# A layer of causal attention and LoRA-FFN on one core: FFN2 with W2 as weight, the residual kept in blocks of 32 tokens, and each diagonal mask in two instructions

## The edit

FFN2 turns its operands round: a block of W2 is the weight and the GELU output is moved, 512 tokens at a time, 24 passes for each of 2 feature halves and 2 token halves. The result is features by tokens. DVE transposes it in blocks of 32 (`add_ffn`) and adds it to `acc`, which now lies in blocks of 32 tokens by 32 features. In this layout the evacuated O is added directly (`evac_o`), since a group now holds every other head of 8 (`heads_of`); `o_dram`, `o_tok` and the special end go. `acc` is loaded and stored in pieces of 128 B, four DMAs each. The stacks of a group come in six DMAs. `BETWEEN` is gone and the table of pieces is new. The first tile of the first burst of a sequence stands in pair 0 (not in the first sequence), `EARLY` is 4 and 2, `gelu` has four buffers, `evac_o` in a pair with a burst comes behind it, W2 is split in two halves (pairs 17 and 0), W1 in pair 13 instead of 12. Each mask is two instructions, each of two heads behind their own exponential. In the last pair FFN2 stands ahead of the product with V.

```diff
-BETWEEN = {
-    2: [("ffn2", 0, 0, 0, 12, 0)],
-    11: [("ffn2", 1, 0, 0, 12, 0)],
+BEHIND = {
+    0: [("ffn1", 0, 0, 1)],
+    1: [("ffn1", 0, 1, MT)],
+    2: [("ffn2", 0, 0, 0, 7)],
...
+    5: [("ffn2", 0, 0, 21, 24), ("ffn2", 0, 1, 0, 4)],
+    6: [("ffn2", 0, 1, 4, 9), ("xn", 0)],
...
+    9: [("ffn2", 0, 1, 19, 24), ("xn", 3)],
+    10: [("ffn1", 1, 0, MT)],
+    11: [("ffn2", 1, 0, 0, 7)],
...
+    17: [("ffn2", 1, 1, 18, 24)],
 }
+FIRST = {**BEHIND, 0: [], 1: [("ffn1", 0, 0, MT)]}
+BURSTS = (1, 10)
+EARLY = (4, 2)
+GELUS = 4
+def heads_of(g):
+    return slice(2 * GH * (g // 2) + g % 2, 2 * GH * (g // 2 + 1), 2)
...
+        acc = sb("acc", [P, 2, DT, S // VW, VW])
...
             def load_acc(b):
-                sp.dma_start(acc[:, b % 2, :, :], x[b, :, :].rearrange("(t p) d -> p t d", p=P)).then_inc(acc_in, 16)
+                for j in range(QUARTERS):
+                    sp.dma_start(acc[VW * j:VW * (j + 1), b % 2, :, :, :],
+                                 x[b, :, :].rearrange("(a r) (t j c) -> j r t a c", r=VW, t=DT, j=QUARTERS)[j])\
+                      .then_inc(acc_in, 16)
...
-                pool.wait_ge(exp_done, 2 * slot + 2)
-                for _, _, _, at, diagonal in columns(slot % NS):
-                    if diagonal:
-                        blk = probs[:, slot % RING, :, at:at + P]
+                for half in range(2):
+                    pool.wait_ge(exp_done, 2 * slot + half + 1)
+                    for _, _, _, at, diagonal in columns(slot % NS):
+                        if diagonal:
+                            blk = probs[:, slot % RING, 2 * half:2 * half + 2, at:at + P]
...
-                passes = [(gg, w, m) for m in range(MT) for gg, w in ((g_hi, w2_hi), (g_hi, w2_lo), (g_lo, w2_hi))]
+                passes = [(gg, w, m) for m in range(MT) for gg, w in ((g_hi, w2_hi), (g_lo, w2_hi), (g_hi, w2_lo))]
                 for n in range(first, until):
                     gg, w, m = passes[n]
-                    last = pe.matmul(work[:, bank, 0:D], gg[:, m, tok], w[:, m, :],
+                    last = pe.matmul(work[:, bank, :], w[:, m, cols], gg[:, m, :],
...
+                part = acc[:, b % 2, g // 2, BANK // VW * half:BANK // VW * (half + 1), HD * (g % 2):HD * (g % 2 + 1)]
+                dve.tensor_tensor(part, part, o_norm[:, :, :], ALU.add).then_inc(o_added, 1)
...
+            def add_ffn(b, c, t):
+                bank, _, end = USE["ffn2", b, c, t]
                 dve.wait_ge(work_ready, end + 1)
+                dve.transpose(o_sb[:, :], work[:, bank, :]).then_inc(work_free[bank], 1)
+                evacuated("ffn2", b, c, t)
+                part = acc[:, b % 2, t, CHUNK // VW * c:CHUNK // VW * (c + 1), :]
+                dve.tensor_tensor(part, part, o_sb[:, :].rearrange("p (a c) -> p a c", c=VW), ALU.add)\
+                   .then_inc(ffn_added, 1)
```

More of the change, by code:

```diff
@@ L105 @@
+BURSTS = (1, 10)
+FFN2_PASSES = 3 * MT
+LN_STATS, LN_RSTD, LN_APPLY, ADD_B2 = 2, 3, (3, 4), (5, 7)
+SCALE_ODD, ADD_M1, SPLIT_XT, SPLIT_M1, ADD_M2, COPY_V, SPLIT_M2 = 10, 10, 11, 13, 15, 16, (17, 0)
 PIECES = 4
 XT_USES = 4
[L108 to L117, removed]
+EARLY = (4, 2)
@@ L120, in _uses, with early_before, work_of @@
+GELUS = 4
+def early_before(b, c):
+    return sum(EARLY) * b + sum(EARLY[:c])
+def work_of(b, p):
+    for what, *arg in (BEHIND if b else FIRST)[p]:
+        if what != "xn" or b + 1 < B:
+            yield what, b + (what == "xn"), *arg
+def heads_of(g):
+    return slice(2 * GH * (g // 2) + g % 2, 2 * GH * (g // 2 + 1), 2)
 def _uses():
     pieces = [("xn", 0, u) for u in range(XT_USES)]
[L124 to L127, removed]
@@ L128, in _uses @@
-    bank, had, end = {}, [0, 0], {}
[L129 to L137, removed]
+    for b in range(B):
+        for p in range(PAIRS):
+            for what, of, *key in work_of(b, p):
+                if what == "ffn1":
+                    pieces += [(what, of, key[0], m) for m in range(*key[1:])]
+                elif what == "xn" or key[3] == FFN2_PASSES:
+                    pieces.append((what, of, *key[:2]))
@@ L138, in _uses @@
+    bank, had, end = {}, [0, 0], {}
+    for piece in pieces:
+        what, b, *key = piece
+        at = sum(key) % 2 if what == "ffn1" else key[1] if what == "ffn2" else key[0] % 2 if b == 0 else 0
+        bank[piece] = at, had[at]
+        had[at] += 1
+        end[piece] = len(end)
     return {piece: (*bank[piece], end[piece]) for piece in bank}
 USE = _uses()
-assert len(USE) == XT_USES * B + B * (2 * MT + 2 * TB)
-STACK_DMAS = 1 + GH // 2
+assert len(USE) == XT_USES * B + B * (2 * MT + 2 * DT)
@@ L606, in scale_odd, with split_pieces @@
                 link(dve.tensor_scalar(odd[:, :, :], rows, scale_sb[:, 0:1], None, ALU.mult))
-            def split_pieces(hi, lo, full, done):
-                n = hi.shape[1] // PIECES
-                pieces = [slice(n * i, n * (i + 1)) for i in range(PIECES)]
+            def split_pieces(hi, lo, full, done, count=PIECES):
+                n = hi.shape[1] // count
+                pieces = [slice(n * i, n * (i + 1)) for i in range(count)]
                 for cols in pieces:
@@ L702, in add_ffn @@
[L702 to L710 removed]
+                link(dve.tensor_tensor(o_norm[:, :, :], o_t[:, :, 0:HD],
+                                       rden[:, :, :].broadcast_to([P, BANK // VW, HD]), ALU.mult))
@@ L771, in _ @@
                                 split_pair(of, 0)
[L772 to L779 removed]
+                    if b == 0 and p == BURSTS[0]:
+                        for t in range(DT):
+                            add_b2(0, t)
+                    if p in BURSTS or end:
+                        evac_slots()
                     if more:
+                        if p == BURSTS[1]:
+                            split_pair(b + 1, 1)
                         if p == LN_STATS:
```

314 lines of the change are left out of this document (120 added, 194 removed), and 22 rows, old and new, of the table BEHIND.

## What the kernel has to compute

```
xn  = layernorm(x)                                    # (8, 1024, 256)
w   = softmax(causal(q @ k^T / 4)),  q = k = v = xn per head
att = w @ v
m1  = even[:4] x odd[:4]   -> (8, 1024, 256)          # outer products of tokens 1..16 of xn
m2  = even[4:] x odd[4:]   -> (8, 256, 1024)
h   = gelu(xn @ (W1 + scale*m1)^T + b1)               # exact gelu
out = x + att + h @ (W2 + scale*m2)^T + b2
```

## The kernel as it stood

| | us |
|---|---|
| median of 3 runs | 925.1 |
| lowest and highest | 924.62 and 926.16 |
| profiled execution, time | 923.95 |
| profiled execution, span | 922.2 |
| PE busy in it | 855.3 (93%) |
| ACT busy | 686.3 (74%) |
| DVE busy | 641.6 (70%) |
| POOL busy | 198.2 (21%) |
| granted TensorE clock, mean | 0.996 of full |

### Profiler output for the unedited kernel

How to read it: one execution, slowest core, us unless ns; L and a number is a source line. 1 busy time by engine, 2 the same in 40 slices (tenths; PEclk the granted TensorE clock), 3 DMA queues, 4 the chain that set the end, 5 groups by cost and what they waited for, 6 DMA issues and landing times.

```text
span 922.2 us, 17555 instructions
## 1 busy us (share of the span) xinstructions
PE 855.3 (93%) x7044; PEld 483.4 (52%) x7044; DVE 641.6 (70%) x1293; ACT 686.3 (74%) x737; POOL 198.2 (21%) x264
## 2 busy tenths in 40 slices
PE   1689999999999999999999999999999999999997
PEld 1255644656455464555646465455645556465564
DVE  7877687767877497765967768677687758772242
ACT  0558788787777777788777877878787787778875
POOL 1102122121322212122121322212123121312211
PEclk9989999999999999999999999999999999999999
DMA  4936256371573625545354635536266461542203
GB/s 133 319 114 193 71 171 195 107 208 22 163 215 116 178 75 160 161 138 155 105 170 121 173 120 170 190 75 197 56 175 193 141 175 61 128 120 75 62 3 97
DMA packets 210033, 126.92 MB, mean 138 GB/s; under 512 B 137056, under 2 KB 178208, under 8 KB 208928
## 3 DMA queue, kind: packets, MB, share of 16 engines
q1 hardware_dynamic: 209952, 125.80, 46.8%
HBM read 83.89 MB, written 41.88 MB: 136 GB/s over the span
## 4 chain that ended last, share of the span: by engine, by line
PE 61%; DVE 24%; ACT 9%; POOL 2%; issue 2%; DMA 2%; SPq 0%; DVEq 0%; ACTq 0%
PE o_ps L470 19%; PE work L485 17%; PE work L498 13%; PE scores L450 11%; ACT probs L402 8%; DVE w_lo L616 4%; DVE w_hi L613 3%; DVE xn L577 3%; DVE w L634 2%; DVE stats L558 2%; POOL probs L394 2%; PE work L510 2%; DVE xt_lo L616 1%; DVE o_sb L668 1%; DVE acc L706 1%
## 5 line engine op out<-in xcount | busy, mean ns | idle before, releaser
L402 ACT ACTIVATE probs<-scores 128x1024 f32<-128x1024 f32 x576 | 555.6, 1024 | 148.8 <-PE scores L450 148.6
L394 POOL TENSOR_SCALAR_AFFINE_SELECT probs<-probs 128x512 f32<-128x512 f32 x256 | 195.6, 781 | 713.2 <-ACT probs L402 713.2
L470 PE MATMUL o_ps<-probs,v_ones 128*32 128x512 f32 (+3 forms) x3072 | 283.9, 494 | 10.9 <-POOL probs L394 4.8
L450 PE MATMUL scores<-q_stack,k_stack 64*128 64x512 f16 (+3 forms) x1536 | 186.7, 331 | 20.3 <-ACT probs L402 11.9
L470 PEld LDWEIGHTS o_ps<-probs,v_ones 128*32 128x32 f32 x3072 | 82.3, 109 | 145.2 <-issue 109.4
L498 PE MATMUL work<-w_hi,g_hi 128*128 128x256 f32 x512 | 155.9, 304 | 0.0
L498 PE MATMUL work<-w_lo,g_hi 128*128 128x256 f32 x512 | 146.1, 285 | 0.0
L498 PE MATMUL work<-w_hi,g_lo 128*128 128x256 f32 x512 | 145.8, 285 | 0.0
L450 PEld LDWEIGHTS scores<-q_stack,k_stack 64*128 64x128 f16 x1536 | 52.2, 94 | 153.9 <-ACT probs L402 102.5
L498 PEld LDWEIGHTS work<-w_hi,g_hi 128*128 128x128 f32 x512 | 96.9, 189 | 44.3 <-issue 41.3
L485 PE MATMUL work<-xt_hi,w_hi 128*128 128x512 f32 x256 | 105.1, 410 | 14.8 <-DVE gelu L713 14.7
(11 more groups left out here) (49 smaller groups left out, 591.4 us busy)
## 6 DMA issues: line engine op xcount, KB each, us to landing
q_stack<-q_dram SPq DMA_DIRECT2D x32, 512.0 KB, 4.9
k_stack<-k_dram SPq DMA_DIRECT2D x64, 256.0 KB, 5.1
q_dram<-xt_pair SPq DMA_DIRECT2D x30, 512.0 KB, 4.8
xn<-x SPq DMA_DIRECT2D x16, 512.0 KB, 5.4
w<-w1t SPq DMA_DIRECT2D x8, 1024.0 KB, 8.8
even<-even_dram SPq DMA_DIRECT2D x8, 1024.0 KB, 5.3
xt_w<-w2t SPq DMA_DIRECT2D x8, 1024.0 KB, 5.8
acc<-x SPq DMA_DIRECT2D x8, 1024.0 KB, 6.8
```

The costliest lines, as they stand in the source:

```text
L394: pool.affine_select(out=blk, in_=blk, compare_op=ALU.is_ge, fill=0.0, base=0, pattern=[[0, GH], [1, P]], channel_multiplier=-1).then_inc( ...
L402: act.activation(probs[:, slot % RING, 2 * half:2 * half + 2, :].rearrange("p h q -> p (h q)"), scores[:, half, :], ACT.Exp, scale=EXP_SCA ...
L450: last = pe.matmul(scores[:, half, h * BANK + at:h * BANK + at + n], k_stack[rows, g % 2, half, kb * P:(kb + 1) * P], q_stack[rows, g % 2, ...
L470: last = pe.matmul(o_ps[VW * j:VW * (j + 1), half, q0 % BANK:q0 % BANK + n], v_ones[:, kb, GH * g + j, :], probs[:, slot % RING, j, at:at ...
```

## Forecast, written ahead of the run

PE and ACT were taken to limit a pair equally at 4.61 us. Sequences 1 to 6 at -3.25 each, the last -3.1, the first +0.95 and the end +1.3 gave -20.35, so 905 us, range 893 to 918.

## On the chip

Change in run time: -3.3%.

The changed kernel takes 894.53 us (median of 4 runs, 894.16 to 894.79), the one before 924.86 on the same chip: 30.3 us less, ratio 0.967 (95% interval 0.9653 to 0.9687). 905 was forecast, with a range of 893 to 918. The sign and the places were right; a third of the gain was missing from the sum.

A forecast was written before the change was run, and what follows sets the result against it.

The forecast's parts named there:

- The frame: Pair of score slots: PE alone or ACT in turn with PE both give 4.61 us; filler beyond 1.63 lengthens it.
- FFN2 turns, +2.3: Twelve pairs a sequence: long 512-column passes replace short ones, +0.19 us each, +2.3 us a sequence (last sequence +1.5).
- Between, 0: Pairs 2 and 11: taking out 12 FFN2 passes each gains 0, as ACT's chain behind a burst takes 6.7 us anyway.
- First burst, -2.85: First FFN1 burst: 12.75 us becomes 9.9, one tile moved to pair 0 and the 1.28 us wait for DVE gone.
- Masks, -1.3: POOL's masks behind the second exponential: splitting them cuts PE's waits, 1.3 us a sequence, between 0.6 and 2.4.
- Two small waits, -0.35 and -0.45: PE's DVE waits: xn transposed in pairs 6 to 9, -0.35; O evacuated before W1's split, -0.45 us a sequence.
- Second burst, -0.6: Pair 10: the transposition of xn leaves it, 0.58 us in the chain; nothing taken for four GELU buffers.
- DVE's added work and small rows, 0: At most 7 us more DVE work a sequence, covered by waits; 128 B residual and output rows land in time: 0.
- a sign of being wrong: The forecast is wrong if FFN2 in pair 2 waits for g_split, DVE stands at the residual, or PE sits before a burst.
- its upper bound of 9.4: Residual load: 8192 packets of 128 B take at least 4.7 us, 9.4 if time went by bytes; room 9.
- Start +1.0, end +1.3: Start: larger, more numerous stack DMAs, +1.0 us (bounds -1.5 and +4); end: three more store issues, +1.3 (0 and 3).

## Review

### Why the prediction was right, and where it was short

- **The frame held.** A pair is 4.61 us by two limits, filler to 1.6 us is free (pair 0 without filler 4.60) and beyond it counts one for one (4.75 with 1.81).
- **FFN2 turns, +2.3: mis-sized, 1.7 measured.** Seven passes took 1.81 us as forecast. I added to 4.61 the difference of the filler alone, but the scores behind them take 0.54 where behind 12 short ones they took 0.58: +0.14 a pair, not +0.19.
- **Between, 0: right.** Leaving the 12 passes out shortens pairs 2 and 11 by 0.2 us each and pair 3 by 0.45, and pair 14 takes 0.7 back: 0.1 us a sequence is left. That the change's own pairs 2 and 11 stay at 6.23 to 6.25 is part of it: the longer turn and scores of 0.54 fill the 0.2.
- **First burst, -2.85: right (-2.81), with one cause too many.** The tile in pair 0 is 1.4 of it. The wait of 1.3 goes by the tile or by DVE's new order, either alone; beyond it the new order is worth 3.3 us in all, mostly through POOL's masks. Four copies are worth 5.4.
- **Masks, -1.3: the size near enough, the cause wrong.** Pairs 3 and 10 lost about 0.45 and 0.65. I gave it to the smaller masks; in the changed kernel whole masks do as well, since the adds of the reloaded O and of b2 no longer stand beside them. That each of them held the masks is shown for b2 by moving it. For the reloaded O in pair 3 (1.43 us of add at 396.73 beside 2.20 of masks at 396.45) no run moves it by itself; the run without the 12 passes, where the masks precede it, has them at 1.22 and the pair at 4.61.
- **Two small waits, -0.35 and -0.45: too small.** Pair 5 lost 0.45. Pair 14 lost 1.05, and this is the largest missing piece: I divided the 3.5 us over 4 records by eight sequences. The pair's own length, 5.68, was in the trace and said 1.07 in each of the first seven (and nothing in the last, where the sum took 0.45 as well); the wait itself is 0.86, and what else lengthens the turn was not followed.
- **Second burst, -0.6: too small.** With the masks' 0.66 the pair lost 1.41. Of the other 0.75 the transposition is 0.41 (from its first start to that of the burst; the 0.58 of the earlier trace rows overlaps it), and the burst's 48 matmuls went from 11.46 to 11.12: 0.34 that I put at nothing, since I took none of the at most 0.4 for the GELU buffers. In the kernel before, two tiles of this burst start about 0.15 late; which change ended that is not separated.
- **DVE's added work and small rows, 0: right.** The splits of the first burst end 3.6 us behind it, FFN2 starts 4.4 behind it. But DVE does stand at the residual, 0.94 us in pair 5, which the prediction had named as a sign of being wrong: issuing the load's four DMAs takes 7.6 us, where it reckoned 4 x 0.55, and 8192 rows at 16.4 ns take 8.4 us, near its upper bound of 9.4. It cost nothing because PE does not wait for that. Rows of 1 KB would give 1.3 us, at the end.
- **Start +1.0, end +1.3: too dark.** The first FFN1 matmuls after the wait start at 50.80 instead of 50.06, but the burst itself has caught up at its end to +0.2. From the last but one product with V to the end of the span it is 13.4 us instead of 12.9: +0.5. The three more issues do cost their 1.3 (12.1 us with one issue), and the 2.0 by which the last product starts later came too (5.56 us behind the one before instead of 3.54); behind it 0.8 less was needed than reckoned, which I did not follow.

The sum of the errors, 0.6 for turns, 0.6 in pair 14, 0.1 in pair 5 and 0.2 in pair 10, less 0.2 for the masks, is the 1.3 us by which a sequence is shorter than forecast. Nearly all lie on one side and do not cancel; with the start they brought the time to 1.5 us above the lower end of the range. What was luck is the size of the masks' term, which came from a wrong cause.

### What to carry to other kernels

When two engines limit a loop equally, cost an edit by the length of each turn of the loop, taken from the trace as the distance of two like instructions, not by totals of waits: a wait split over records and engines hides in such totals. Work that is free is free only up to the next limit, so look for turns below it (pair 0, the place behind the bursts) before speeding up any instruction. And a long elementwise operation can hurt an engine that shares nothing with it in the program; where two engines run beside each other, compare the same instruction with and without its neighbour.

### What the runs showed of the hardware that was not expected

- Two masks on POOL (128 partitions x 512 each) took 1.22 to 1.23 us alone, 2.20 beside a DVE add of 1.35 with both inputs in SBUF, and 2.53 beside one of 1.65 with another two-input operation of 1.23 ahead of it; the add, alone 1.21 to 1.23, is drawn out as well. Where the masks started first (398.44 in the run without the 12 passes), they kept their 1.22 and the add took 1.65.
- A mask of half the size takes 0.41 us where a whole one takes 0.63 to 0.64; from these two sizes about 0.19 of each, nearly a third of the whole, is fixed (an estimate).
- Four DMAs of 256 KB each from DRAM in rows of 128 B occupied SP's queue for 7.6 us, where one of 1 MB in rows of 1 KB took 0.38 to 0.59; a row of 128 B took 16.4 ns of a DMA engine. Yet each of the small ones and the large one landed in 6.3 us of median behind its issue.
